# Routing logits in a pass of their own ahead of the shared experts, in both feed-forwards of a macaron block

**Profiler page.** The page is one execution under the profiler, slowest core; times in us unless marked ns, Lnnn a source line. Parts: engine busy times, 40 slices in busy tenths (PEclk is TensorE's granted clock), DMA queues, the critical chain, the costliest instruction groups (busy, mean ns, idle before and its releaser), DMA issues.

```text
span 804.5 us, 17060 instructions
## 1 busy us (share of the span) xinstructions
PE 687.4 (85%) x4582; PEld 598.8 (74%) x4582; DVE 569.3 (71%) x1737; ACT 460.1 (57%) x1466; POOL 357.0 (44%) x456
## 2 busy tenths in 40 slices
PE   4696959998658979999999999999998986699991
PEld 3686849997546768878787778778887885699981
DVE  5877737777448886879786887878664576477756
ACT  3772226666226656767676776767775641366650
POOL 1754625555113333443454334534441256155546
PEclk9898979999889999999999999999999999799996
DMA  9415528742501100000000000000003224344428
GB/s 320 172 66 208 187 84 239 227 126 81 210 1 39 55 25 1 1 2 1 0 0 0 0 0 0 0 0 0 2 1 127 111 84 152 87 135 128 132 80 302
DMA packets 39095, 68.13 MB, mean 85 GB/s; under 512 B 9793, under 2 KB 27681, under 8 KB 37217
## 3 DMA queue, kind: packets, MB, share of 16 engines
q1 hardware_dynamic: 32208, 48.15, 19.1%
q0 software_dynamic: 6816, 19.15, 6.3%
HBM read 41.85 MB, written 28.63 MB: 88 GB/s over the span
## 4 chain that ended last, share of the span: by engine, by line
PE 37%; issue 25%; POOL 18%; DVE 9%; DMA 5%; ACT 4%; SPq 1%; POOLq 0%; DVEq 0%; ACTq 0%
PE B L435 9%; POOL prob L1828 8%; PE B L437 7%; PE B L436 7%; POOL xs_d L1753 5%; POOL qsb L1822 3%; PE B L672 2%; PE B L825 2%; DVE nmax L1609 2%; PE B L794 1%; DVE B L1608 1%; PE B L752 1%; DMA yg<-yt_d 1%; DMA small<-in_small 1%; PE B L715 1%
## 5 line engine op out<-in xcount | busy, mean ns | idle before, releaser
L1828 POOL TENSOR_TENSOR prob<-prob,rcp 128x512 f32<-128x512 f32 x96 | 98.9, 1041 | 166.8 <-DVE rcp L1614 166.8
L1097 ACT ACTIVATE prob<-B,nmax 128x128 f32<-128x128 f32 (+1 forms) x256 | 106.4, 433 | 38.0 <-DVE nmax L1609 38.0
L1785 POOL DMA_INDIRECT yt_d<-yb,dest x78 | 78.2, 1003 | 86.9 <-ACT yb L1029 77.2
L1753 POOL DMA_INDIRECT xs_d<-xn,slot x64 | 65.6, 1024 | 67.4 <-DVE slot L1328 36.6
L1609 DVE TENSOR_REDUCE nmax<-B 128x2 f32<-128x512 f32 (+1 forms) x96 | 66.4, 692 | 3.3
L1196 DVE TENSOR_TENSOR qtl<-B,qth 128x512 fp32r<-128x512 f32 x32 | 22.1, 690 | 62.5 <-ACT qth L1087 62.5
L435 PE MATMUL B<-we_h,rxh 128*128 x156 | 59.5, 381 | 3.5 <-issue 1.7
L435 PE MATMUL B<-gs_h,xh 128*128 128x352 f32 (+1 forms) x128 | 46.5, 363 | 18.3 <-DVE xl L1196 14.7
L1196 DVE TENSOR_TENSOR rxl<-B,rxh 128x256 fp32r<-128x256 f32 x78 | 33.1, 425 | 39.7 <-ACT rxh L1009 39.3
L825 PE MATMUL B<-ident,prob 128*128 128x128 f32 x384 | 56.5, 275 | 0.3 <-ACT pt L1105 0.3
L1097 ACT ACTIVATION_READ_ACCUMULATOR prob<-B,nmax 128x1 f32 x256 | 55.1, 215 | 0.0
(11 more groups left out here) (235 smaller groups left out, 2396.5 us busy)
## 6 DMA issues: line engine op xcount, KB each, us to landing
xs<-xs_d SPq DMA_DIRECT2D x78, 136.0 KB
yg<-yt_d SPq DMA_DIRECT2D x16, 256.0 KB, 4.4
we_raw<-in_we SPq DMA_DIRECT2D x4, 704.0 KB, 11.1
xs_d<-in_padrows SPq DMA_DIRECT2D x16, 136.0 KB
keep_d<-web SPq DMA_DIRECT2D x2, 1024.0 KB, 10.3
wo_raw<-in_wo SPq DMA_DIRECT2D x2, 1024.0 KB, 8.9
yg_kv<-yt_d SPq DMA_DIRECT2D x8, 256.0 KB, 2.9
web<-keep_d SPq DMA_DIRECT2D x2, 1024.0 KB, 11.2
```

The lines of the kernel that those rows point to most:

```text
L1097: last = fn(prob[:, u, i * w:(i + 1) * w], B[u][:, i * w:(i + 1) * w], ACT.Exp, bias=nmax[:, u, i:i + 1], accum_out=rsum[:, u, i:i + 1])
L1753: G.indirect_dma_start(out=xs_d[:, :], out_offset=bass.IndirectOffsetOnAxis(slot[:, t, j:j + 1], 0), in_=xn[:, t, :], in_offset=None).then ...
L1785: G.indirect_dma_start(out=yt_d[:, :], out_offset=bass.IndirectOffsetOnAxis(dest[:, s % 4:s % 4 + 1], 0), in_=yb[:, s % NY, :], in_offset= ...
L1828: G.tensor_tensor(place, place, rcp[:, u, 0:nh].unsqueeze(2).broadcast_to([P, nh, 512 // nh]), ALU.mult).then_inc(g_n, 1)
```

**Timings so far.**

| | before |
|---|---|
| time, median of 3 (lowest to highest) | 808.11 us (807.18 to 808.77) |
| the profiled execution's own time | 806.32 us |
| its span in the profile | 804.5 us |
| TensorE matmuls busy | 687.4 us (85%) |
| VectorE busy | 569.3 us (71%) |
| ScalarE busy | 460.1 us (57%) |
| GpSimd busy | 357.0 us (44%) |
| GpSimd's share of the chain that ended last | 18%, 5% of it the token scatter at L1753 |

**Computes.**

```python
x = x + 0.5 * ffn(layernorm(x))
x = x + attention(layernorm(x))
x = x + 0.5 * ffn(layernorm(x))

# ffn: 8 experts of width 176, the best 2 of each token, and a shared expert of width 352
scores = sigmoid(xf @ gate_w.T)
topk_w, topk_idx = top_k(scores, 2)
topk_w = topk_w / (topk_w.sum(-1, keepdims=True) + 1e-20) * 2.5
shared_out = silu(xf @ shared_wg.T) * (xf @ shared_wu.T) @ shared_wd.T
h = silu(einsum('td,efd->etf', xf, exp_wg)) * einsum('td,efd->etf', xf, exp_wu)
all_out = einsum('etf,edf->etd', h, exp_wd)
picked = all_out[topk_idx, arange(T)[:, None]]
routed_out = (topk_w[..., None] * picked).sum(1)
```

**Patch.** A feed-forward now makes two passes over its tiles. The first transposes a tile, makes its high and low parts and multiplies them by the logits' 8 columns alone; the parts of all 16 tiles are kept in buffers that lie over others which are free at that time. The routing of batches 0 and 1 stands in this pass, that of batch 2 and the tables in the second, which multiplies by the shared gate and up weights. The low parts of all weights are on VectorE (four of them were on GpSimd), and the order of loads and of weight preparation follows. The down weights of the experts are kept in DRAM (`keep_d`) by 16 pieces during the routed steps of the first feed-forward, where four copies stood ahead of them. Behind the second feed-forward's routed experts there are now 8 down projections (6 before).

```diff
-DOWNS_FIRST = [NT, 10]
+DOWNS_FIRST = [NT, 8]
+NKEEP = 16
...
-        HIGH = ["gate", "up", "e10", "e11", "wb", "sd", "e01", "qa", "e00", "wa"]
-        LOW_V = ["gate", "up", "sd", "qa", "e00", "wa"]
-        LOW_G = ["e10", "e11", "wb", "e01"]
+        HIGH = ["gate", "up", "sd", "e10", "qa", "e11", "e00", "e01", "wa", "wb"]
...
+        LOGITS = (B[2], B[1], B[3])
+
+        def routing_step(b):
+
+            z = BATCHES[b][1]
+            return z + 1 if z < NT else NT
...
-            low_done(sp, "wb")
-            low_done(sp, "wa")
-            for i, t_ in enumerate((wea_h, wea_l, web_1, web_2)):
-                sp.dma_start(keep_d[:, i, :, :], t_[:, :, :].bitcast(F32)).then_inc(sp_keep, 16)
...
+                    if f == 0 and 0 <= s - 8 - NRAW < NKEEP:
+
+                        if s == 8 + NRAW:
+                            low_done(sp, "wb")
+                            low_done(sp, "wa")
+                        i, half = divmod(s - 8 - NRAW, 4)
+                        es = slice(2 * half, 2 * half + 2)
+                        t_ = (wea_h, wea_l, web_1, web_2)[i]
+                        sp.dma_start(keep_d[:, i, es, :], t_[:, es, :].bitcast(F32)).then_inc(sp_keep, 16)
...
+            def gate(f, t):
+
+                pe.wait_ge(v_xl, f * NT + t + 1)
...
+                bank = [LOGITS[b] for b, (a, z) in enumerate(BATCHES) if a <= t < z][0]
+                for k in range(KH):
+                    last = split3(mm, bank[:, t * NE:(t + 1) * NE], xh_all[f][:, t, k, :], xl_all[f][:, t, k, :],
+                                  gs_h[:, k, 0:NE], gs_l[:, k, 0:NE], k == 0, k == KH - 1)
+                last.then_inc(t_l, 1)
+
             def up(f, t):
                 T = f * NT + t
-                pe.wait_ge(v_xl, T + 1)
+                if t == 1:
+                    pe.wait_ge(a_en, (f + 1) * len(BATCHES))
                 if t >= 2:
                     pe.wait_ge(v_h, T - 1)
-                for name, c, bank, s_ in (("gate", GATE, B[t % 2], t_g), ("up", UP, B[2 + t % 2], t_u)):
-                    if T == 0:
-                        low_done(pe, name)
+                if T == 0:
+                    low_done(pe, "up")
+                for c, bank, s_ in ((slice(NE, NE + SFF), B[t % 2], t_g), (UP, B[2 + t % 2], t_u)):
                     for k in range(KH):
-                        last = split3(mm, bank[:, 0:c.stop - c.start], xh[t % 2][:, k, :], xl[t % 2][:, k, :],
+                        last = split3(mm, bank[:, 0:SFF], xh_all[f][:, t, k, :], xl_all[f][:, t, k, :],
                                       gs_h[:, k, c], gs_l[:, k, c], k == 0, k == KH - 1)
                     last.then_inc(s_, 1)
...
                 for t in range(NT):
-                    if t + 1 < NT:
-                        xt(f, t + 1)
-                    for b, (a, z) in enumerate(BATCHES):
-                        if t == z + 3:
-                            rank(b)
                     if not (f == 1 and t == 0):
-                        up(f, t)
-
-                last_b = len(BATCHES) - 1
+                        if t + 1 < NT:
+                            xt(f, t + 1)
+                        gate(f, t)
+                    ranks(t)
+                for t in range(NT):
+                    up(f, t)
+                    ranks(NT + t)
+                    if t == 3:
+                        count()
+
...
                     down(t, t >= 2)
-                    if t == 2:
-                        rank(last_b)
-                        count()
...
+                def routing(i, late):
+
+                    first, second = (sigmoid, ties, chosen, positions), (compare, counted, weights_of_picks, slots)
+                    for b in range(len(BATCHES)):
+                        p = i - routing_step(b)
+                        if 0 <= p < 4:
+                            (second if late else first)[p](b)
+                            if late and p == 1 and b == len(BATCHES) - 1:
+                                all_members()
...
+                    if f == 0 and t in (8, 9, 10, 12):
+                        low_weights({8: "sd", 9: "e10", 10: "qa", 12: "e11"}[t])
+
+                n = DOWNS_FIRST[f]
+                low_hidden(0)
+                for t in range(n):
+                    if t + 1 < n:
+                        low_hidden(t + 1)
+                    add_down(t)
+                    if f == 0 and t in (1, 3, 5, 8):
+                        low_weights({1: "e00", 3: "e01", 5: "wa", 8: "wb"}[t])
...
-                if f == 0:
-                    for i in range(4):
-                        rstd_of(i)
-                    low_weights("e10")
-                    rstd_of(4)
-                    rstd_of(5)
-                    low_weights("e11")
-                    rstd_of(6)
-                    rstd_of(7)
-                    low_weights("wb")
-                    scatter(0)
-                    low_weights("e01")
-                else:
-                    rstd_of(7)
-                    scatter(0)
-                scatter(1)
-                scatter(2)
+                for i in range(8) if f == 0 else (7,):
+                    rstd_of(i)
+                for b in range(len(BATCHES)):
+                    scatter(b)
```

More of the change, by code:

```diff
@@ L144, in build @@
         fold.close()
+        turned = ExitStack()
+        xh_2 = sb("xh_2", [P, NT, KH, P], F32R, c=turned)
+        xl_2 = sb("xl_2", [P, NT, KH, P], F32R, c=turned)
+        turned.close()
         wq1_h = sb("wq1_h", [P, NH * P], F32R)
@@ L174, in build @@
         apart.close()
+        turned = ExitStack()
+        xh_1 = sb("xh_1", [P, NT, KH, P], F32R, c=turned)
+        xl_1 = sb("xl_1", [P, NT, KH, P], F32R, c=turned)
+        turned.close()
+        xh_all, xl_all = (xh_1, xh_2), (xl_1, xl_2)
         wea_h = sb("wea_h", [P, NE, HID], F32R)
@@ L240, in build @@
         nmr = sb("nmr", [P, NT])
-        lg = sb("lg", [P, NT, NE])
-        en = lg
+        en = sb("en", [P, NT, NE])
         sg = sb("sg", [P, NT, NE])
@@ L274, in build @@
         sp_gs = sem("sp_gs")
+        sp_gu = sem("sp_gu")
         sp_x1 = sem("sp_x1")
@@ L298, in build @@
         v_wl = sem("v_wl")
-        g_wl = sem("g_wl")
         v_one = sem("v_one")
@@ L311, in build @@
         v_xl = sem("v_xl")
+        t_l = sem("t_l")
         t_g = sem("t_g")
         t_u = sem("t_u")
-        a_lg = sem("a_lg")
         a_sl = sem("a_sl")
@@ L400, in low_done @@
         def low_done(eng, name):
-            if name in LOW_V:
-                eng.wait_ge(v_wl, LOW_V.index(name) + 1)
-            else:
-                eng.wait_ge(g_wl, LOW_G.index(name) + 1)
+            eng.wait_ge(v_wl, HIGH.index(name) + 1)
         GATE = slice(0, NE + SFF)
@@ L458, in _ @@
             gs = d["gs"].rearrange("(k p) n -> p k n", p=P)
-            for c in (GATE, UP):
-                sp.dma_start(gs_raw[:, :, c], gs[:, :, c]).then_inc(sp_gs, 16)
+            sp.dma_start(gs_raw[:, :, GATE], gs[:, :, GATE]).then_inc(sp_gs, 16)
             sp.dma_start(x[:, 2:6, :], x_v[:, 2:6, :]).then_inc(sp_x1, 16)
@@ L467, in load_up @@
                 sp.dma_start(we_raw[:, k, half, :], we[:, k, half, :]).then_inc(sp_we[name], 16)
-            load_up("e10")
-            load_up("e11")
             load(mask, "mask", sp_c)
             load(small, "small", sp_c)
-            load(web_raw, "web", sp_wb)
+            sp.dma_start(gs_raw[:, :, UP], gs[:, :, UP]).then_inc(sp_gu, 16)
             for i, (c, w) in enumerate(SHARED_CHUNKS):
                 sp.dma_start(wsd_raw[0:w, i, :], d["wsd"][c:c + w, :]).then_inc(sp_sd, 16)
+            load_up("e10")
+            sp.dma_start(wqa_raw[:, :, :], d["wqa"].rearrange("(k p) n -> p k n", p=P)).then_inc(sp_qa, 16)
+            load_up("e11")
+            load_up("e00")
             load_up("e01")
-            load_up("e00")
             load(wea_raw, "wea", sp_wa)
-            sp.dma_start(wqa_raw[:, :, :], d["wqa"].rearrange("(k p) n -> p k n", p=P)).then_inc(sp_qa, 16)
+            load(web_raw, "web", sp_wb)
             sp.dma_start(xs_d[NE * REG:ROWS, :], d["tailrows"]).then_inc(sp_tail, 16)
@@ L506, in ffn @@
                     sp.wait_ge(v_ux, NSEQ)
-                    sp.wait_ge(sp_keep, 4 * 16)
+                    sp.wait_ge(sp_keep, NKEEP * 16)
                     for i, t_ in enumerate((wea_h, wea_l, web_1, web_2)):
@@ L578, in xt @@
                 last.then_inc(t_xt, 1)
+            def gate(f, t):
+                pe.wait_ge(v_xl, f * NT + t + 1)
+                if t == 0 and f == 0:
+                    low_done(pe, "gate")
+                if t == 0 and f == 1:
+                    pe.wait_ge(a_t, NUNIT * NHG * NSEQ)
+                bank = [LOGITS[b] for b, (a, z) in enumerate(BATCHES) if a <= t < z][0]
[3 more added lines that the diff above has]
+                last.then_inc(t_l, 1)
             def up(f, t):
                 T = f * NT + t
-                pe.wait_ge(v_xl, T + 1)
+                if t == 1:
```

(70 more changed lines are left out.)

**Outcome.** The edit hardly moved the run time (-0.25%).

| | before | changed |
|---|---|---|
| time, median of 17 runs each | 808.11 us (805.91 to 809.70) | 805.60 us (804.24 to 809.06) |
| ratio, 95% interval | | 0.9975 (0.9965 to 0.9985) |
| the profiled execution's own time | 806.32 us | 805.74 us |
| its span in the profile | 804.5 us | 803.7 us |
| TensorE matmuls busy | 687.4 us (85%) | 720.6 us (90%) |

The change is faster by 0.25%, 2.5 us. The forecast was 790 us with a range of 781 to 799: the direction held, and the size was too large by a factor of seven.

A forecast was written before the change was run, and what follows sets the result against it. With GpSimd's token scatter off the path, TensorE, with VectorE beside it, was to bound the kernel; earlier expert starts (-8, -9), faster clock (-4) and moved down projections (+3) summed to -18 us: 790 us, range 781 to 799.

The forecast's parts named there:

- start of the first routed experts: First feed-forward, ahead of its routed experts: they begin some 8 us earlier, with down projections until about 104 us.
- first routed experts, by the clock: First feed-forward's routed experts: they start without the slow clock that follows the idle stretch, about 2 us saved.
- stage ahead of the second routed experts: Second feed-forward: logits until 637 us, products until 670, eight down projections until 683; experts begin about 9 us earlier.
- second routed experts, by the clock: Second feed-forward's routed experts: they start without the slow clock that follows the idle stretch, about 2 us saved.
- two more down projections at the end: Behind the second routed experts: two down projections at 1.4 us move there, 3 us back.
- The scatter was the limit: Both feed-forwards: GpSimd's token scatter sets the stage's end; started earlier, it should end some 25 us ahead of the down projections.
- The added matmuls: TensorE, both feed-forwards: six small matmuls a tile at 0.126 us, 0.76 us a tile, 12 us for each feed-forward.
- The other side: First pass: engine relay over 2 us a tile leaves shared products at lowered clock, 20 us more, 810 us; slower 0.04.
- the stage's marks: First feed-forward, as estimates: logits until 43 us, shared products until 77, down projections until about 104.
- The 4 us that I allowed for VectorE's subtractions: Four more weight subtractions move onto VectorE, partly among the down projections; 4 us allowed.

**Why the prediction was right about the scatter and wrong about the gain.**

**The main cause.** Moving the routing ahead took the token scatter off the path, as forecast, but the pass that made this possible runs TensorE at half of its clock: matmuls of 8 columns each, start to start 0.21 us where the first two tiles of the second feed-forward still took 0.11. With 256 columns in those matmuls, 248 of them useless, the full clock was granted for about half of the first feed-forward's pass and all of the second's, the spacing there was 0.12 us, and the kernel took 795.4 us instead of 805.6; with 128 columns the clock stayed at 0.50 and the time at 805.7. So giving the clock back closes about 10 of the 15.6 us between forecast and result.

Step by step, the six terms of the forecast, with what each stage measured (changed minus before) and what it measured with the 256 columns (from that run's trace, as 105.11, 195.79, 603.40, 678.93, 762.76 and 793.1 us for the ends of the stages):

| term | forecast | changed | 256 columns |
|---|---|---|---|
| start of the first routed experts | -8 | -3.6 | -7.1 |
| first routed experts, by the clock | -2 | +0.5 | +0.5 |
| attention | 0 | -1.3 | -0.8 |
| stage ahead of the second routed experts | -9 | +1.6 | -5.1 |
| second routed experts, by the clock | -2 | -1.7 | -2.0 |
| two more down projections at the end | +3 | +3.7 | +3.1 |
| sum | -18 | -0.8 | -11.4 |

- **The scatter was the limit: right.** It landed at 80.3 and 675.8 us in the changed kernel, 28 and 13 us before the routed experts began.
- **The added matmuls: the step that failed.** I priced six small matmuls a tile at the 0.126 us of the ranking matmuls, 12 us in each feed-forward. That row was taken where TensorE stood among 352-column products at full clock; in the new pass one costs 0.213 us, 20 us in each, and the ranking matmuls themselves cost 1.8 times as much there, 2.28 us for ten against 1.26. At full clock the price would have held: the first two tiles of the second feed-forward paid 0.11 us. Where a price was measured is part of the price. The stage ahead of the second routed experts shows it: -9 forecast, +1.6 measured, -5.1 with the clock given back. Of the 10.6 us that it missed by, 7 are in the logits' pass: counted from the end of the attention the forecast gave it 26 us (from 611, where it began before the change, to 637), it took 33 (606.4 to 639.5), and 27 with 256 columns.
- **The other side had the mechanism, with a wrong limit.** I named a first pass of over 2 us a tile that leaves the shared products at a lowered clock, and gave it little weight because I thought of the relay of engines as its cause. In the changed kernel TensorE counts as busy for 9.6 to 9.8 of 10 us in most of the pass: not the relay, but the slow clock. A tile took 1.62 us where nothing else stood between two tiles, and 1.9 us on average with the rankings, not far from the 2 us that I had named; and the clock did stay low into the shared products: until 46 and 644 us.
- **The first feed-forward: the stage's marks held up to the down projections, which were mis-sized.** The logits were to last until 43 us and the shared products until 77; they lasted until 43.1 and 77.7, so the mark of 43 had room for the slow pass. The 4 us that this stage missed by were lost behind it: from the first transposition of a hidden tile to the first routed product the changed kernel takes 30.9 us, and with 256 columns too, where my stages had 27. The 4 us that I allowed for VectorE's subtractions were about right: TensorE waits 4.4 us for low parts of hidden tiles behind the four that stand there, of 1.61 to 2.28 us. With these waits 16 projections at 1.4 us come to 27 us; the 1.7 us ahead of the first and the 1.6 us from the start of the last product to the routed experts come on top. VectorE still beats GpSimd: with four subtractions moved there the kernel took 813.3 us.
- **The first routed experts: wrong, cause not shown.** They begin without the slow clock that they had before, worth about 2 us in the second feed-forward (-1.7 measured), yet took 0.5 us longer. At the start of the 18th of the 39 tiles they were 1.1 us ahead of the kernel before, at the start of the last one 0.5 us behind. The 16 copies of down weights to DRAM now run beside them, and the first is issued at 145.9 us, as the 19th tile begins; the mean DMA rate of the stage rose from 158 to 203 GB/s. The second feed-forward has no copies and kept its lead to the end. That the copies cost these 1.6 us fits all of this, but no run took them away.
- **What the clock doesn't cover.** With the 256 columns the terms still miss by 2.5 us in the first routed experts and by 3.9 us ahead of the second; the latter is in part the slow start of the shared products, which that run still has (clock 0.83 from 630 to 640 us). What makes the clock fall there stays open.
- **The end: right.** Two more down projections cost 3.7 us where 3 were forecast.

**What to carry to other kernels.**

Before you split a narrow product off a wide one, ask at what clock the new pass will run: price its matmuls from a row inside a stretch of the same kind, and afterwards read the spacing of their starts, since an engine that counts as busy for 98% of a stretch can be running at half rate, as TensorE did here from 620 to 630 us. If the clock is what is lost, columns that nobody wants can be cheaper than none: here 248 useless columns a matmul gave back 10 us, and 120 gave back nothing in the median. And work that is moved between VectorE and GpSimd is to be priced with the other engine running, not alone.

**What the runs showed of the hardware that was not expected.**

- A pass of matmuls with their weight loads, busy for 9.8 of 10 us with 8 columns and 9.9 with 128, ran at the 0.50 clock from 620 to 630 us; with 256 columns it ran at 1.00 from 610 to 630 us, where it was busy for only 8.6 and 8.0 of 10 us.
- The recorded clock of the changed kernel read 1.00 from 11 to 43 us, while the spacing of its matmuls, 0.21 us, was that of the 0.50 stretch at 620 us.
- VectorE's subtraction on 128x1408 took 1.61 us with GpSimd idle and 4.83 us while GpSimd subtracted.
